# Attention tiles that read their values in place, write the exponential twice and convert half an expert's weights each

### What is the reference?

```python
        def _sliding_window_attn(q, k, v):
            ...
            kc, vc = (ctx(k), ctx(v))
            scores = jnp.einsum('bhnrd,bhncd->bhnrc', qb, kc)
            ...
            scores = jnp.where(valid[None, None], scores.astype(jnp.float32), neg_inf)
            attn = jax.nn.softmax(scores, axis=-1).astype(q.dtype)
            out = jnp.einsum('bhnrc,bhncd->bhnrd', attn, vc)
...
        for e in range(E):
            h = jax.nn.silu(jnp.einsum('bsd,dh->bsh', x, Wg[e])) * jnp.einsum('bsd,dh->bsh', x, Wu[e])
            out = out + gates[..., e:e + 1] * jnp.einsum('bsh,hd->bsd', h, Wd[e])
```

### What was edited?

- The copy of a tile's values into VR is gone. The products read VB where it stands.
- PH is now a second exponential of the scores in PSUM, written as float16 ahead of the float32 one, and not a copy of P32. ACT's wait for DVE stands between the two.
- The product of PH with 36 columns becomes two products with 18 columns each, and all three products of a head accumulate in the same 18 columns. TensorE gets 48 products a tile, not 32.
- DVE's addition of the two groups of 18 columns (SM) is gone. It normalises out of PSUM.
- Expert weights are converted half an expert a tile: one of gate and up (512 columns) and half of down (256 columns), on ACT (high) and on POOL (low), the last expert's too, which was converted after attention before.

```diff
@@ -129,14 +129,11 @@
         QE = sb("QE", [P, 2, 4, 8, 4, 64], F16)
         KS = sb("KS", [P, 2, 4, 512], F16)
         VB = sb("VB", [P, NT, HEADS, 36], F16)
-        VW = HEADS * 36
-        VR = sb("VR", [P, 4, VW], F16)
         VBf = VB[:, :, :, :].rearrange("p t h w -> p (t h w)")
         MX = sb("MX", [P, 2, 8, 2], F32)
         P32 = sb("P32", [P, 2, 512], F32)
         PH = sb("PH", [P, 2, 1024], F16)
         PL = sb("PL", [P, 2, 1024], F16)
-        SM = sb("SM", [P, 8, 18], F32)
         RS = sb("RS", [P, 8, 2], F32)
         YA = VB[:, :, :, :].rearrange("p t h w -> p (t h w)")[:, 0:NT * K * D * 2].bitcast(F32)\
@@ -245,7 +242,6 @@
         s_shift = sem("s_shift")
         s_st = [sem("s_st0"), sem("s_st1")]
         s_exp = [sem("s_exp0"), sem("s_exp1")]
-        s_ph = [sem("s_ph0"), sem("s_ph1")]
         s_pl = [sem("s_pl0"), sem("s_pl1")]
         s_pv = sem("s_pv")
         s_o = sem("s_o")
@@ -315,6 +311,16 @@
             eng.dma_start(WS[:, par, 2, :].rearrange("p (c n) -> p c n", c=HC),
                           Wd[bass.ds(e, 1)].rearrange("o (c p) n -> p (o c) n", p=P)).then_inc(s_ws[par], 16)
+
+        def gate_or_up(e, k, low):
+            at = e * EW + 2 * H * low + H * k
+            return WE[:, at:at + H]
+
+        def down_chunks(e, k, low):
+            return down_half(e, low)[:, 2 * k:2 * k + 2, :]
+
+        def staged_down(e, k):
+            return WS[:, e % 2, 2, :].rearrange("p (h n) -> p h n", h=HC)[:, 2 * k:2 * k + 2, :]
         OCOL = 288
         xt_bank = [bank[7], bank[7], bank[0], bank[1]]
@@ -463,27 +469,23 @@
                 last = pool.memset(halves[1][:, 512 * piece:512 * piece + 512], 0.0)
             last.then_inc(s_zeros[1], 1)
-            def low_halves(e):
-
-                pool.wait_ge(s_wh[e % 2], e // 2 + 1)
-                g_hi, u_lo = WE[:, e * EW:e * EW + 2 * H], WE[:, e * EW + 2 * H:e * EW + 4 * H]
-                pool.tensor_tensor(u_lo, WS[:, e % 2, 0:2, :].rearrange("p k n -> p (k n)"), g_hi, ALU.subtract)
-                pool.tensor_tensor(down_half(e, 1),
-                                   WS[:, e % 2, 2, :].rearrange("p (h n) -> p h n", h=HC),
-                                   down_half(e, 0),
-                                   ALU.subtract).then_inc(s_wl[e % 2], 1)
+            def low_halves(e, k):
+
+                pool.wait_ge(s_wh[e % 2], 2 * (e // 2) + k + 1)
+                pool.tensor_tensor(gate_or_up(e, k, 1), WS[:, e % 2, k, :], gate_or_up(e, k, 0), ALU.subtract)
+                pool.tensor_tensor(down_chunks(e, k, 1), staged_down(e, k), down_chunks(e, k, 0), ALU.subtract)\
+                    .then_inc(s_wl[e % 2], 1)
             def lead(t):
                 pass
             def follow(t):
-                if t % 2 and t != NT - 1:
-                    e = t // 2
-                    low_halves(e)
-                    if e + 2 < E:
-
-                        pool.wait_ge(s_wl[e % 2], e // 2 + 1)
-                        load_expert(pool, e + 2, e % 2)
+                e = t // 2
+                low_halves(e, t % 2)
+                if t % 2 and e + 2 < E:
+
+                    pool.wait_ge(s_wl[e % 2], 2 * (e // 2 + 1))
+                    load_expert(pool, e + 2, e % 2)
             load_expert(pool, 0, 0)
             load_expert(pool, 1, 1)
@@ -507,7 +509,6 @@
                                 out=routed[:, :], out_offset=bass.IndirectOffsetOnAxis(ap=pos[:, k, t:t + 1], axis=0),
                                 in_=XHL[q][:, k, j, :], in_offset=None).then_inc(s_sent, 16)
-            low_halves(E - 1)
             last_row = pool.to_reg(N * K - 1)
@@ -599,17 +600,11 @@
                 act.wait_ge(s_x2t, q + 1)
                 act.activation(XN2T[:, q % 2, :], xt_bank[q][:, :], ACT.Copy).then_inc(s_x2ev, 1)
-            def weights_high(e):
+            def high_halves(e, k):
                 act.wait_ge(s_ws[e % 2], 48 * (e // 2 + 1))
-                act.activation(WE[:, e * EW:e * EW + 2 * H],
-                               WS[:, e % 2, 0:2, :].rearrange("p k n -> p (k n)"), ACT.Copy)
-                act.activation(down_half(e, 0),
-                               WS[:, e % 2, 2, :].rearrange("p (h n) -> p h n", h=HC), ACT.Copy).then_inc(s_wh[e % 2], 1)
-
-            def values(t):
-
-                act.activation(VR[:, t % 4, :], VBf[:, t * VW:t * VW + VW], ACT.Copy)
+                act.activation(gate_or_up(e, k, 0), WS[:, e % 2, k, :], ACT.Copy)
+                act.activation(down_chunks(e, k, 0), staged_down(e, k), ACT.Copy).then_inc(s_wh[e % 2], 1)
             def shift(t):
@@ -619,27 +614,22 @@
                 if t == 1:
                     act.wait_ge(s_mt, 1)
                     shift(0)
-                    act.wait_ge(s_lo, 3 * NQ)
-                    values(0)
             def follow(t):
                 if t == NT - 2:
                     normed_out(1)
                 for gp in (0, 1):
                     act.wait_ge(s_st[gp], t + 1)
+                    act.activation(PH[:, t % 2, 512 * gp:512 * gp + 512], bank[2 + gp][:, :], ACT.Exp)
                     if t > 0:
                         act.wait_ge(s_pl[gp], t)
                     act.activation(P32[:, gp, :], bank[2 + gp][:, :], ACT.Exp).then_inc(s_exp[gp], 1)
-                    act.wait_ge(s_exp[gp], t + 1)
-                    act.activation(PH[:, t % 2, 512 * gp:512 * gp + 512], P32[:, gp, :], ACT.Copy).then_inc(s_ph[gp], 1)
                     if gp == 0 and t >= 2:
                         output_out(t - 2)
                 if t != NT - 1:
                     act.wait_ge(s_mt, t + 2)
                     shift(t + 1)
-                    values(t + 1)
-                if t % 2 and t != NT - 1:
-                    weights_high(t // 2)
+                high_halves(t // 2, t % 2)
                 if t == NT - 3:
                     normed_out(0)
@@ -648,7 +638,6 @@
             output_out(NT - 2)
             output_out(NT - 1)
-            weights_high(E - 1)
             act.wait_ge(s_gin, 1)
             act.activation(m2[:, tiles(BATCHES[0])], m2[:, tiles(BATCHES[0])], ACT.Exp).then_inc(s_gexp, 1)
             for q in BATCHES[1]:
@@ -809,11 +798,11 @@
                     pe.wait_ge(s_x2, t - 1)
                 for g in range(4):
                     for r in range(4):
-                        r1, at = 64 * (r % 2), 36 * (2 * g + r // 2)
-                        col, at_v = 256 * g + 64 * r, 36 * (4 * g + r)
-                        mm(bank[4 + t % 2][r1:r1 + 64, at:at + 36], PH[:, t % 2, col:col + 64], VR[:, t % 4, at_v:at_v + 36],
-                           g == 0 and r < 2)
-                        pv = mm(bank[4 + t % 2][r1:r1 + 64, at:at + 18], PL[:, t % 2, col:col + 64], VR[:, t % 4, at_v:at_v + 18], False, True)
+                        r1, at, col = 64 * (r % 2), 18 * (2 * g + r // 2), 256 * g + 64 * r
+                        o, v = bank[4 + t % 2][r1:r1 + 64, at:at + 18], VB[:, t, 4 * g + r, :]
+                        mm(o, PH[:, t % 2, col:col + 64], v[:, 0:18], g == 0 and r < 2)
+                        mm(o, PH[:, t % 2, col:col + 64], v[:, 18:36], False)
+                        pv = mm(o, PL[:, t % 2, col:col + 64], v[:, 0:18], False, True)
                 pv.then_inc(s_pv, 1)
             def follow(t):
@@ -939,7 +928,7 @@
             pe.wait_ge(s_table, 2)
             for par in (0, 1):
-                pe.wait_ge(s_wl[par], E // 2)
+                pe.wait_ge(s_wl[par], E)
             load_base(0)
             rows_in(0)
             experts(ffn_step)
@@ -1105,12 +1094,10 @@
             def normalise(t):
                 dve.wait_ge(s_pv, t + 1)
-                pv = bank[4 + t % 2][:, 0:288].rearrange("p (v w) -> p v w", w=36)
-                step(dve.tensor_reduce(SM[:, :, :], pv.rearrange("p v (k w) -> p v w k", k=2), AX.X, ALU.add))
-                sm = SM[:, :, :].rearrange("p v (b w) -> p v b w", b=2)
-                step(dve.reciprocal(RS[:, :, :], sm[:, :, :, 8]))
+                pv = bank[4 + t % 2][:, 0:144].rearrange("p (v b w) -> p v b w", v=8, b=2)
+                step(dve.reciprocal(RS[:, :, :], pv[:, :, :, 8]))
                 dve.tensor_tensor(O[:, t % 2, :].rearrange("p (b v d) -> p v b d", b=2, d=HD),
-                                  sm[:, :, :, 0:8], RS[:, :, :].unsqueeze(3).to_broadcast([P, 8, 2, HD]),
+                                  pv[:, :, :, 0:8], RS[:, :, :].unsqueeze(3).to_broadcast([P, 8, 2, HD]),
                                   ALU.mult).then_inc(s_o, 1)
             def follow(t):
@@ -1132,7 +1119,7 @@
                     expert_rows(0)
                 for gp in (0, 1):
                     half = slice(512 * gp, 512 * gp + 512)
-                    dve.wait_ge(s_ph[gp], t + 1)
+                    dve.wait_ge(s_exp[gp], t + 1)
                     dve.tensor_tensor(PL[:, t % 2, half], P32[:, gp, :], PH[:, t % 2, half], ALU.subtract).then_inc(s_pl[gp], 1)
                 if t > 0:
                     if t > 1:
```

### What does the profiler show before the change?

One profiled execution on the slowest core, in us unless ns is written; L12 is line 12 of the kernel. 1 busy time (PEld: TensorE's weight loads), 2 busy tenths in 40 slices (PEclk: granted clock), 3 DMA queues, 4 the chain that ended last, 5 costly groups with the idle time before them and its releaser, 6 DMA issues.

```text
span 323.9 us, 6605 instructions
## 1 busy us (share of the span) xinstructions
PE 209.6 (65%) x2231; PEld 144.1 (44%) x2231; DVE 225.0 (69%) x559; ACT 186.4 (58%) x349; POOL 134.3 (41%) x151
## 2 busy tenths in 40 slices
PE   0447847788769653963610018999999999999300
PEld 0324535455547433841510003666666666666200
DVE  1888766979898998397874004777777777777336
ACT  1245728698889854542110004788888888888321
POOL 8870000624664443006767760243434343434411
PEclk9997989697997975555555556999999999999955
DMA  5664767173272230001113112111111111100084
GB/s 141 158 184 137 216 141 242 25 205 102 96 131 88 99 97 1 2 1 43 49 41 112 60 42 64 43 50 43 51 51 45 45 51 51 38 23 27 1 263 126
DMA packets 39152, 27.43 MB, mean 85 GB/s; under 512 B 16700, under 2 KB 36032, under 8 KB 39120
## 3 DMA queue, kind: packets, MB, share of 16 engines
q1 hardware_dynamic: 33792, 16.42, 19.2%
q0 software_dynamic: 4192, 10.51, 9.9%
q10 hardware_dynamic: 1136, 0.08, 0.2%
HBM read 17.07 MB, written 10.38 MB: 85 GB/s over the span
## 4 chain that ended last, share of the span: by engine, by line
PE 32%; DVE 31%; ACT 15%; issue 9%; DMA 6%; POOL 5%; SPq 1%; ACTq 0%; POOLq 0%; DVEq 0%
PE bank L703 25%; POOL routed L506 5%; DVE QE L1209 4%; DVE QE L1199 4%; ACT QE L666 4%; PE bank L914 4%; ACT QE L662 4%; ACT P L632 3%; DMA VB<-expert_out 2%; DVE MX L1100 2%; DVE X L982 2%; DMA X<-in_x_dram 2%; ACT PH L634 2%; DVE C L1217 1%; DVE PL L1136 1%
## 5 line engine op out<-in xcount | busy, mean ns | idle before, releaser
L519 POOL DMA_INDIRECT expert_out<-QE,XG x39 | 40.7, 1044 | 74.0 <-DVE QE L1205 71.1
L703 PE MATMUL bank<-WE,XGT 128*128 x234 | 59.3, 391 | 1.0 <-DVE XGT L1190 0.9
L670 ACT ACTIVATE QE<-bank 128x512 f16<-128x512 f16 x78 | 45.8, 588 | 6.3 <-PE bank L914 6.2
L662 ACT ACTIVATE QE<-bank 128x512 f32<-128x512 f32 x39 | 23.3, 597 | 38.5 <-PE bank L703 36.9
L506 POOL DMA_INDIRECT routed<-QKX,pos x32 | 31.4, 980 | 29.3 <-DVE pos L1085 20.2
L1136 DVE TENSOR_TENSOR PL<-P,PH 128x512 f16<-128x512 f32 x32 | 28.8, 911 | 11.4 <-ACT PH L634 10.9
L1199 DVE TENSOR_TENSOR QE<-QE,bank 128x512 f32<-128x512 f32 x39 | 26.8, 688 | 8.8 <-ACT QE L662 8.6
L1209 DVE TENSOR_TENSOR QE<-QE 128x512 f16<-128x512 f32 x39 | 27.0, 692 | 8.5 <-ACT QE L666 7.3
L703 PE MATMUL bank<-WE,QE 128*128 x312 | 32.1, 246 | 0.8 <-DVE QE L1205 0.8
L703 PEld LDWEIGHTS bank<-WE,XGT 128*128 128x128 f16 x234 | 21.8, 100 | 21.5 <-issue 3.5
L1190 DVE COPY XGT<-bank 128x256 f16<-128x256 f16 x39 | 11.4, 291 | 27.1 <-PE bank L884 27.1
(11 more groups left out here) (166 smaller groups left out, 453.1 us busy)
## 6 DMA issues: line engine op xcount, KB each, us to landing
parts<-QKX SPq DMA_DIRECT2D x28, 128.0 KB, 2.6
XG<-routed SPq DMA_DIRECT2D x39, 64.5 KB, 1.8
WS<-in_L_ffn_Wg_dram POOLq DMA_DIRECT2D x8, 256.0 KB, 2.9
WS<-in_L_ffn_Wu_dram POOLq DMA_DIRECT2D x8, 256.0 KB, 3.1
WS<-in_L_ffn_Wd_dram POOLq DMA_DIRECT2D x8, 256.0 KB, 4.4
KS<-parts SPq DMA_DIRECT2D x4, 512.0 KB
VB<-expert_out SPq DMA_DIRECT2D x4, 512.0 KB, 5.7
QE<-parts SPq DMA_DIRECT2D x16, 96.0 KB
```

What stands on the lines that cost most here:

```text
L519: pool.indirect_dma_start(out=expert_out[:, :], out_offset=bass.IndirectOffsetOnAxis(ap=XG[:, u, 2 * D:XW].bitcast(I32), axis=0), in_=YS[: ...
L662: act.activation(SG[:, s % 2, :], bank[s % 2][:, :], ACT.Silu).then_inc(s_silu, 1)
L670: return act.activation(HT[:, p, k, :], bank[4 + p][:, :].bitcast(F16)[:, H * k:H * k + H], ACT.Copy)
L703: return pe.matmul(o, a, b, start=start, stop=stop, skip_group_check=True)
```

### What were the times without the change?

| | before |
|---|---|
| median of 3 runs | 327.85 us (325.75 to 328.73) |
| the profiled execution's own time | 325.72 us |
| its span in the trace | 323.9 us |
| mean granted TensorE clock | 0.818 |
| busy: PE, DVE, ACT, POOL | 209.6, 225.0, 186.4, 134.3 us |
| matrix multiplies (PE instructions) | 2231 |

### What happened to the run time?

The kernel now needs 3.5% less time.

The changed kernel took 315.88 us in the median (315.29 to 316.85, 4 runs) against 326.8 us (325.67 to 328.73, 4 runs) for the kernel before: a ratio of 0.9653, 95% interval 0.9611 to 0.9696. It is 3.5% faster, more than twice the gain that was forecast. The profiled execution took 315.29 us with a span of 313.6 us, against 325.72 and 323.9 us.

The account below looks back on a forecast made before the run. It took a loop through TensorE, ScalarE and VectorE to bound steady attention: 1.1 us a pair off, 0.5 us back, 0.6 us over eight pairs is 4.8 us, so 327.85 - 4.8 = 323.0 us, range 318.5 to 327.5.

Parts of the forecast that it names:

- the sum had 0.6 us: Pair of steady attention tiles: 1.1 us off the loop, 0.5 us back for TensorE, so 0.6 us; eight pairs 4.8 us.
- not one engine but a loop through three of them bounds the tile: Steady attention: normalised output, turned scores on TensorE, ScalarE's exponential, VectorE's PL and normalisation form the loop; a pair takes 10.3 us.
- the split of the weight conversions costs 0.37 us a pair on ScalarE and brings little else: ScalarE's two conversions become four, costing about 0.37 us a pair; halving GpSimd's conversions brings PL little or a small gain.
- the missing addition (SM) is worth 0.9 us a pair, less half a microsecond for TensorE's 16 more products: VectorE loses two additions a pair, 0.89 us directly on the loop; 0.5 us is put back for TensorE's added products.
- VectorE's and ScalarE's savings overlap, so that 1.1 of 1.9 us a pair count,: Attention loop: VectorE and ScalarE lose 1.9 us a pair, which overlap, so 1.1 us comes off the loop.
- PL starts no earlier, as two exponentials stand where exponential and copy stood,: VectorE's PL in a tile: two ScalarE exponentials replace exponential and copy ahead of it, so its start gains nothing.
- TensorE takes back 0.5 us a pair: TensorE's 16 more products a tile take 0.44 us, 0.9 us a pair at reduced clock; 0.5 us was charged.

### Why was the prediction right in direction and too small?

It forecast 323.0 us (318.5 to 327.5) and faster with a chance of 0.62; measured were 315.88 us against 326.8 us, below the range. Faster was right, and the gain was 10.9 us where 4.8 were forecast: for a pair of attention tiles the sum had 0.6 us, and the traces show 2.6 us. The main cause of the measured outcome is that a steady attention tile went from 5.18 to 3.85 us, since after the change ScalarE runs from tile to tile without a wait, with no instruction of VectorE on the loop held for long by GpSimd. For a pair of tiles ScalarE was busy for 9.12 of 10.3 us before and for 7.53 of 7.7 us after: 1.6 us less work and 1.0 us less waiting. TensorE's lower clock in some tiles of the kernel before is a small part of the 2.6 us: a pair at a granted clock of 0.84 took 10.46 us there, and one at 1.00 took 10.15 us. The nine tiles between the fourth and the thirteenth took 34.66 us against 46.56.

- **That not one engine but a loop through three of them bounds the tile** was right for the kernel before. ScalarE sat idle in it, in the profiled pair for 0.23 and 0.65 us, waiting for TensorE, which waited for VectorE's output.
- **That the split of the weight conversions costs 0.37 us a pair on ScalarE and brings little else** was wrong, and this is the step that failed most. It was read correctly that the mean of 1013 ns of PL (VectorE's subtraction that makes the low halves of the exponentials) came from GpSimd, and this was then priced at nothing, for the same work would disturb every tile. The disturbance is not shared out by the amount of work. It depends on which instruction meets the conversion and on whether the loop has room. With whole experts, two PL that need 1.4 us took 3.14 us in one tile of the pair read (2.64 us in one of the next pair) and the other tile could not make it up. In the changed kernel they take 1.67 us together in one tile and 0.75 and 0.69 us in the next. Split alone in the kernel before gave a time of 322.67 us, 4.2 us less than its own before, and whole experts put back into the changed kernel cost 4.5 us. Each time ScalarE's part and GpSimd's part were split or joined together. So it is shown what the split brings, and only argued that most of it is PL's.
- **That the missing addition (SM) is worth 0.9 us a pair, less half a microsecond for TensorE's 16 more products** was right as far as it went: alone in the kernel before it gave 0.24 us a tile and 2.4 us in all. It missed that the multiply after it changes from two SBUF inputs to one in PSUM. With the addition back in the changed kernel, that multiply took 1.21 us and not 0.29 in most tiles and the time was 325.69 us; with its reciprocals moved to PSUM and the addition kept, it took 0.29 us in all, and the time was 316.91 us. So 8.8 us of what the addition costs in the changed kernel come with the hold, the lower TensorE clock in its steady pairs included (0.83 against 1.00). The kernel before paid none of it (its 16 multiplies took 0.29 us each), and the split alone did not bring the hold either (0.29 us in 15 of 16), as there the values copy still kept GpSimd's start behind the multiply. The change needed this part so that its other parts did not undo each other.
- **That VectorE's and ScalarE's savings overlap, so that 1.1 of 1.9 us a pair count,** was wrong as a rule for adding: with the split and the shorter loop beside them, the pair lost 2.6 us. Once the loop was short, ScalarE's queue was the whole path: in the traces, the values copied again cost 0.49 us a tile and the high half copied again 0.36 us. In the times of the whole kernel those two cost 1.1 us and 0.35 us, within the spread of the runs, and why that is so little stays open. A difference between kernels in the first tiles, where GpSimd's first conversions meet other VectorE work, would be a candidate and was not tested. In the one trace with the values copied the first three tiles took 14.59 us where they took 17.07 us, but with the high half copied 16.87 us, and there 1.7 us less lie ahead of attention, where the two kernels do the same work.
- **That PL starts no earlier, as two exponentials stand where exponential and copy stood,** was wrong by 0.17 us for the second PL of a tile, which starts 1.12 us after the first exponential of its half, where it was 1.29 us. The first PL starts after 1.69 us in both tiles of a pair, behind VectorE's row maxima, where it was 1.27 us in one tile and 2.89 us in the other. The larger miss is ScalarE's own gain, for which the sum had nothing: two independent exponentials overlap, the second starts 0.50 us after the first, which takes 0.60 us, while a copy that depends on the first starts after 0.63 us. The Trainium skill, page "ScalarE: Activation LUTs", section "What ACT_TABLE_LOAD costs", gives 186 ns and 0.833 ns a column for such an instruction with immediate scale and bias, an estimated 612 ns for 512 columns, and an overlap of some 93 ns between neighbours; the trace agrees, with 597 ns and 0.10 us.
- **That TensorE takes back 0.5 us a pair** was too dark, as far as the traces tell; no run changed the number of products alone. In the changed kernel no ScalarE instruction of a steady tile waits for TensorE. The granted clock stood at 1.00 (2.4 GHz) in the pairs read. In the pair that the prediction used it was 0.83, with the products at 0.50 (1.2 GHz), but in 9 of the 16 tiles of the kernel before the products stood at 1.00 as well. At 1.00 a product starts every 16 ns and not every 27, so that 16 more are an estimated 0.25 us a tile.

### What did the runs show of the hardware?

A VectorE tensor_tensor with both inputs in SBUF that starts while a GpSimd tensor_tensor with both inputs in SBUF runs is over only after that instruction's end (multiply of 128 columns: 1.22 us against 0.29, over 0.16 us after the conversion's end; PL of 512 columns: 1.41 us against 0.69, over 0.55 us after it). With one of the inputs in PSUM the same multiply took 0.29 us in all 16 tiles, in the steady ones beside the same conversion. GpSimd pays too: its 512-column conversion of "down" weights took 1.15 us where VectorE was not at PL, and 1.59 us where it was. The Trainium skill says of GpSimd, page "GPSIMD Engine Reference", section "Key points", that it shares its SBUF interfaces with VectorE, with contention against instructions in a 2-port mode or with two SBUF inputs. By that rule the multiply out of PSUM goes free and the one out of SBUF does not; the traces agree, 286 ns and 1208 ns in the median.

### What carries over to other kernels?

Where GpSimd works beside VectorE, list VectorE's instructions with two SBUF inputs on the critical loop and give each one input in PSUM, or see that GpSimd's start does not fall just ahead of them; moving the right 16 columns can be worth more than removing an instruction. Split background work over all tiles, as a loop has room for a little in each and none for a lot in one. And where savings lie on different engines around a loop, do not discount them as overlapping nor add them: take each part back alone from the full change, and put each alone into the kernel before, for the two differ (for the sum here 1.26 us a tile taken back, against 0.24 us put in).
